# Window attention with a depthwise convolution: the group normalisations in three slots, their arithmetic on GpSimd, and a new order on ScalarE

**Profiler page.** The page is one execution under the profiler, slowest core; times in us unless marked ns, Lnnn a source line. Parts: engine busy times, 40 slices in busy tenths (PEclk is TensorE's granted clock), DMA queues, the critical chain, the costliest instruction groups (busy, mean ns, idle before and its releaser), DMA issues. The chain is left out here.

```text
span 1100.5 us, 37436 instructions; the slowest of 8 cores (1091.6 to 1100.5 us)
## 1 busy us (share of the span) xinstructions
PE 915.1 (83%) x15696; PEld 708.6 (64%) x15696; DVE 872.6 (79%) x2032; ACT 726.6 (66%) x1435; POOL 647.1 (59%) x725
## 2 busy tenths in 40 slices
PE   2699998999989897989989897989988997985108
PEld 1477876776767666777667666777666776763104
DVE  3356676879888998889888998889887997887870
ACT  0466665767767776777757875787767885874430
POOL 0544443567646775667756775667656775675350
PEclk9999999989989999999989998999989998997559
DMA  7300002000310003000300003000000100000010
GB/s 201 112 3 2 3 11 82 17 18 25 103 32 11 25 25 114 22 19 25 112 24 10 26 25 114 23 18 28 23 22 11 39 11 26 22 26 24 36 54 29
DMA packets 18168, 42.77 MB, mean 39 GB/s; under 512 B 2896, under 2 KB 15440, under 8 KB 17104
## 3 DMA queue, kind: packets, MB, share of 16 engines
q1 hardware_dynamic: 16400, 39.00, 10.8%
q10 hardware_dynamic: 1600, 1.37, 0.5%
HBM read 20.64 MB, written 19.73 MB: 37 GB/s over the span
## 5 line engine op out<-in xcount | busy, mean ns | idle before, releaser
L878 POOL TENSOR_TENSOR yt<-yt,prod 128x448 f32<-128x448 f32 (+1 forms) x240 | 253.2, 1055 | 200.4 <-ACT prod L745 182.2
L1167 DVE SCALAR_TENSOR_TENSOR psC<-x1m,weff,psC 128x392 f32<-128x392 f32 (+1 forms) x434 | 272.5, 628 | 7.5 <-ACT psC L721 5.4
L849 POOL TENSOR_TENSOR sT<-sT,mx 128x392 f32<-128x392 f32 x192 | 160.4, 844 | 105.3 <-DVE mx L983 102.3
L856 POOL TENSOR_TENSOR P<-P,rc 128x392 f32<-128x392 f32 x192 | 161.2, 851 | 57.9 <-DVE rc L997 56.6
L388 PE MATMUL psR<-xn,wm 128*128 128x400 f32 x384 | 169.8, 525 | 11.9 <-POOL xts L865 8.9
L388 PE MATMUL psO<-om,wm 128*128 128x392 f32 x256 | 124.2, 570 | 47.9 <-DVE ots L1004 47.1
L465 PE MATMUL psO<-PT,V 49*32 49x49 f32 x6144 | 108.8, 209 | 46.3 <-ACT PT L701 45.1
L465 PEld LDWEIGHTS psO<-PT,V 49*32 49x32 f32 x6144 | 81.9, 108 | 95.1 <-ACT PT L701 79.3
L691 ACT ACTIVATE P<-sT 128x392 f32<-128x392 f32 x192 | 102.0, 531 | 62.3 <-POOL sT L849 62.1
L976 DVE TENSOR_TENSOR sT<-psS,BM 128x392 f32<-128x392 f32 x192 | 107.4, 559 | 44.1 <-PE psS L409 42.3
L745 ACT ACTIVATE prod<-x1t,weff 128x448 f32<-128x448 f32 (+1 forms) x240 | 138.1, 625 | 0.4
(11 more groups left out here) (110 smaller groups left out, 1843.3 us busy)
## 6 DMA issues: line engine op xcount, KB each, us to landing
Xm<-in_x SPq DMA_DIRECT2D x7, 1568.0 KB, 8.1
out<-ym SPq DMA_DIRECT2D x55, 196.0 KB, 1.9
Xt<-in_x SPq DMA_DIRECT2D x16, 392.0 KB, 10.2
out<-yt SPq DMA_DIRECT2D x23, 224.0 KB, 2.2
Xm<-in_x SPq DMA_DIRECT2D x2, 784.0 KB, 11.7
out<-ym SPq DMA_DIRECT2D x7, 224.0 KB, 1.9
out<-yt SPq DMA_DIRECT2D x7, 140.0 KB, 2.6
out<-Xm SPq DMA_DIRECT2D x2, 224.0 KB, 2.0
```

The costliest lines, as they stand in the source:

```text
L849: TT(v, v, per_window(mx[:, u, :]), ALU.subtract).then_inc(centred, 1)
L856: TT(v, v, per_window(rc[:, u, :]), ALU.mult).then_inc(probs, 1)
L878: TT(acc, acc, product(q, i), ALU.add).then_inc(conv_p, 1)
L1167: v_.scalar_tensor_tensor(out=out, in0=v, scalar=weff[:, n % 2, 0, tap:tap + 1], in1=acc, op0=ALU.mult, op1=ALU.add).then_inc(conv_m, 1)
```

**Starting point.**

| | before |
|---|---|
| median of the runs | 1103.47 us |
| the profiled execution's own time | 1102.33 us |
| span of its slowest core | 1100.5 us |
| granted TensorE clock of that core, mean | 0.935 |
| busy: TensorE | 915.1 us (83%) |
| busy: VectorE | 872.6 us (79%) |
| busy: ScalarE | 726.6 us (66%) |
| busy: GpSimd | 647.1 us (59%) |

**Reference program.**

```python
x = x + window_attention(_gn(x))     # windows of 7 x 7, shifted by 3, 6 heads, relative bias, mask, projection
x = x + depthwise_conv3x3(_gn(x))    # padding SAME, plus a bias

def _gn(v, G=32, eps=1e-5):
    B_, H_, W_, C_ = v.shape
    g = v.reshape(B_, H_, W_, G, C_ // G)
    m = jnp.mean(g, axis=(1, 2, 4), keepdims=True)
    s = jnp.var(g, axis=(1, 2, 4), keepdims=True)
    return ((g - m) / jnp.sqrt(s + eps)).reshape(v.shape)
```

**Patch.** The normalisation of k now takes three slots: statistics gathered (VectorE), first averages and second moments in the next, second averages, deviations, weights and padding in the one after. TensorE writes the averages into a bank of psR, ScalarE copies them out, GpSimd does the arithmetic and the padding. rs, nb1 and nt get two buffers. ScalarE's slot is put in another order, GpSimd's too, the convolution's lags become 14, image 1's input statistics are taken two strips per slot in image 0's slots, and the drain's last bank is psO instead of psC, with another wait ahead of it.

```diff
-LAG_STATS, LAG_NORM, LAG_SCORES, LAG_OUT, LAG_PROJ, LAG_CONV, LAG_TAIL = -10, -1, 1, 2, 3, 12, 13
+LAG_STATS, LAG_NORM, LAG_SCORES, LAG_OUT, LAG_PROJ, LAG_CONV, LAG_TAIL = -11, -1, 1, 2, 3, 14, 14
-        drain_tail = parts(TAIL_DRAIN * TAIL_STEP, TAIL_ROWS - 2, [psR[:, 0, :], psC[:, 0, :]])
+        drain_tail = parts(TAIL_DRAIN * TAIL_STEP, TAIL_ROWS - 2, [psR[:, 0, :], psO[:, 0, :]])
...
# TensorE, slot
-                if closes(*a2):
-
-                    pe.wait_ge(gn[0], upto(GN_DVE[0], a2[0], 8, IMAGES - 1))
-                if closes(*e2):
-
-                    pe.wait_ge(gn[1], upto(GN_DVE[1], e2[0], 9, IMAGES - 1))
...
                 if closes(*e1):
-                    averages(1, e1[0], 0, s, o)
+                    averages(1, e1[0], 0, b)
+                if closes(*e2):
+                    averages(1, e2[0], 1, b)
                 if closes(*a1):
-                    averages(0, a1[0], 0, s, o)
+                    averages(0, a1[0], 0, b)
+                if closes(*a2):
+                    averages(0, a2[0], 1, b)
...
-                if closes(*e1):
-                    averages(1, e1[0], 1, s, o)
-                if closes(*a1):
-                    averages(0, a1[0], 1, s, o)
...
-            pe.wait_ge(conv_m, 8 * ((IMAGES - 1) * STRIPS + MAIN_DRAIN))
+            pe.wait_ge(taken[1], 2 * IMAGES)
...
# ScalarE
+            def take_averages(k, n, i, b):
+
+                if live(*b):
+                    act.wait_ge(qk_done, upto(3, gidx(*b), 3))
+                act.wait_ge(averaged[k], upto(2, n, i + 1, IMAGES - 1))
+                act.wait_ge(gn[k], upto(GN[k], n - 1, GN[k], IMAGES - 1))
+                c0 = ST0 + 8 * k + 4 * i
+                A(avg[:, k, i, :], psR[:, place(*b, 2), c0:c0 + 2], ACT.Copy, scale=1.0 if i else -1.0).then_inc(taken[k], 1)
...
-                act.wait_ge(low_t, upto(1, g - 1, 1))
+                act.wait_ge(low_t, upto(1, g - 2, 1))
...
# ScalarE, slot
-                if live(*m):
-                    normalise(*m, 0)
+                tail = streamed(*c, 2 * TAIL_DRAIN)
                 if streamed(*cm, MAIN_DRAIN):
                     first_tap(*cm)
                 if live(*m):
+                    normalise(*m, 0)
                     normalise(*m, 1)
-                if streamed(*c, 2 * TAIL_DRAIN):
-                    products(*c, c[1] % 2 * 2 + 0)
                 if live(*s):
                     exponentials(*s, 0)
+                if live(*m):
+                    split(*m)
                 if live(*b):
                     evacuate_qk(*b, 0)
+                if live(*o):
+                    evacuate_pt(*o, 0)
                 if live(*s):
                     exponentials(*s, 1)
-                if live(*o):
-                    evacuate_pt(*o, 0)
                 if live(*b):
                     evacuate_qk(*b, 1)
+                if live(*o):
+                    evacuate_pt(*o, 1)
                 if live(*s):
                     exponentials(*s, 2)
-                if live(*o):
-                    evacuate_pt(*o, 1)
...
                 if live(*o):
                     evacuate_pt(*o, 2)
-                if live(*m):
-                    split(*m)
-                if streamed(*c, 2 * TAIL_DRAIN):
-                    products(*c, c[1] % 2 * 2 + 1)
+                if tail:
+                    products(*c, c[1] % 2 * 2 + 0)
...
                 if live(*b):
                     evacuate_v(*b, 1)
+                if tail:
+                    products(*c, c[1] % 2 * 2 + 1)
...
# GpSimd
+            def second_moments(k, n):
+
+                pool.wait_ge(taken[k], upto(2, n, 1, IMAGES - 1))
+                TT(dv[:, k, :], mv[:, k, :, 0], avg[:, k, 0, :], ALU.add).then_inc(gn[k], 1)
+                after(k, n, 1)
+                TT(t2[:, k, :], dv[:, k, :], dv[:, k, :], ALU.mult).then_inc(gn[k], 1)
+                after(k, n, 2)
+                TT(t2[:, k, :], t2[:, k, :], mv[:, k, :, 1], ALU.add).then_inc(gn[k], 1)
...
+                TT(gve[:, k, :], avg[:, k, 1, :], eps[:, :], ALU.add).then_inc(gn[k], 1)
+                after(k, n, 4)
+                TT(rs[:, k, n % 2, :], gve[:, k, :], half[:, :], ALU.pow).then_inc(gn[k], 1)
...
+            def conv_weights(n):
...
+                inverse_deviations(1, n)
+                TT(mfill[:, :], avg[:, 1, 0, :], bp[:, :], ALU.add).then_inc(gn[1], 1)
+                TT(weff[:, p, :, :], cw[:, :, :], rs[:, 1, p, :].unsqueeze(2).to_broadcast([128, 2, 9]), ALU.mult).then_inc(gn[1], 1)
...
+            def pads(n):
+
+                copy = nc.gpsimd.tensor_copy
...
+                copy(x1main(n, 1, R - 2, 1, 3), x1main(n, 1, R - 2, 57, 3)).then_inc(fixed, 1)
+                copy(x1tail(n, 0, 128, 1, C - 2, 1, 3), x1tail(n, 0, 128, 1, C - 2, 57, 3)).then_inc(fixed, 1)
...
# GpSimd, slot
-                if streamed(*c, 2 * TAIL_DRAIN):
-                    add_products(*c, c[1] % 2 * 2 + 0)
+                if streamed(*c1, 2 * TAIL_DRAIN):
+                    add_products(*c1, c1[1] % 2 * 2 + 1)
                 if live(*s):
                     centre(*s, 2)
                     normalise(*s, 0)
-                if streamed(*c, 2 * TAIL_DRAIN):
-                    add_products(*c, c[1] % 2 * 2 + 1)
+                if tail:
+                    add_products(*c, c[1] % 2 * 2 + 0)
...
+                if closes(*e1):
+                    second_moments(1, e1[0])
+                if closes(*a1):
+                    second_moments(0, a1[0])
+                if closes(*a2):
+                    input_norm(a2[0])
+                if closes(*e2):
+                    conv_weights(e2[0])
+                    pads(e2[0])
...
# VectorE, slot
-                if closes(*e1):
-                    norm_mean(1, e1[0])
-                if closes(*a1):
-                    norm_mean(0, a1[0])
...
-                if closes(*e1):
-                    norm_var(1, e1[0])
-                if closes(*a1):
-                    norm_var(0, a1[0])
...
-                if closes(*e1):
-                    norm_finish(1, e1[0])
-                    pads(e1[0])
-                if closes(*a1):
-                    norm_finish(0, a1[0])
```

More of the change, by code:

```diff
@@ L79, in swin_conv_kernel @@
         xn = sb("xn", [128, 2, XN])
-        nt = sb("nt", [TAIL, TOK])
+        nt = sb("nt", [TAIL, 2, TOK])
         xts = sb("xts", [128, 2, XN], f32r)
@@ L123, in swin_conv_kernel @@
         half = sb("half", [128, 2])
+        ones = sb("ones", [128, 2])
+        eps = sb("eps", [128, 2])
         bp = sb("bp", [128, 2])
@@ L135, in swin_conv_kernel @@
         t2 = sb("t2", [128, 2, 2])
-        gme = sb("gme", [128, 2, 2])
+        avg = sb("avg", [128, 2, 2, 2])
         gve = sb("gve", [128, 2, 2])
-        rs = sb("rs", [128, 2, 2])
-        nb1 = sb("nb1", [128, 2])
+        rs = sb("rs", [128, 2, 2, 2])
+        nb1 = sb("nb1", [128, 2, 2])
         mfill = sb("mfill", [128, 2])
@@ L201, in swin_conv_kernel @@
         x1_stats = sem("x1_stats")
+        gathered = [sem("gathered1"), sem("gathered2")]
+        averaged = [sem("averaged1"), sem("averaged2")]
+        taken = [sem("taken1"), sem("taken2")]
         gn = [sem("gn1"), sem("gn2")]
-        gn_pe = [sem("gn1_pe"), sem("gn2_pe")]
-        gn_pow = [sem("gn1_pow"), sem("gn2_pow")]
         fixed = sem("fixed")
@@ L213, in swin_conv_kernel @@
         stored_t = [sem("stored_t0"), sem("stored_t1")]
-        GN_DVE = [9, 15]
+        GN, GATHER = [6, 11], [3, 4]
         FIX = 12
@@ L336, in slot @@
                 m = n + 2
-                if r == 3 and 1 <= m < IMAGES:
+                if r == 2 and 1 <= m < IMAGES:
                     if m == 1:
@@ L508, in project, with averages @@
                 mixed(psO[:, tl, 0:TOK], slice(c0, c0 + 128), om[:, :], ots[:, :], True).then_inc(proj_done, 1)
-            def averages(k, n, i, s, o):
+            def averages(k, n, i, b):
                 src = t2[:, k, :] if i else mv[:, k, :, 0]
[L515 to L521, removed]
+                if i:
+                    pe.wait_ge(gn[k], upto(GN[k], n, 3, IMAGES - 1))
+                else:
+                    pe.wait_ge(gathered[k], upto(GATHER[k], n, GATHER[k], IMAGES - 1))
+                pe.wait_ge(v_out, upto(2, gidx(*b) - 1, 2))
+                pe.wait_ge(qk_out, upto(4, gidx(*b), 1))
                 for tl in range(2):
                     c0 = ST0 + 8 * k + 4 * i + tl
-                    p = psS[:, 2, c0:c0 + 1]
+                    p = psR[:, place(*b, 2), c0:c0 + 1]
                     mm(p, G[:, 0, 128 * tl:128 * tl + 128], src[:, 0:1], start=True, stop=False)
                     last = mm(p, G[:, 1, 128 * tl:128 * tl + 128], src[:, 1:2], start=False, stop=True)
-                last.then_inc(gn_pe[k], 1)
+                last.then_inc(averaged[k], 1)
             def slot(n, r):
@@ L623, in _, with split_weights @@
                 act.dma_start(dst, src).then_inc(consts, 16)
-            act.wait_ge(consts, 16 * CONSTS)
```

(144 more changed lines are left out.)

90 lines of the change are left out of this document (8 added, 82 removed).

**After the run.** Faster: a run takes 4.1% less time than it did.

| | before | after |
|---|---|---|
| median of the runs | 1103.26 us (4 runs) | 1057.83 us (4 runs) |
| ratio, 95% interval | | 0.959 [0.9573, 0.9606] |
| profiled span, slowest core | 1100.5 us | 1056.1 us |
| up to the first strip's attention output | 66.0 us | 60.4 us |
| from there to the 64th (the body) | 942.9 us | 917.9 us |

The change took 45 us off. The lower rows cut each span at VectorE's low part of the attention output, which it computes once per strip. By them 5.6 us fell at the start, 24.9 us in the body and 13.9 us at the end. Some executions run some per cent slower, with cores of one die at a lower clock; the medians hold them all, the ratios leave the slower ones out.

What follows compares the result with a forecast made beforehand. VectorE and TensorE were taken as both nearly full, a strip passing about every 14 us. Sum: 1103.5 - 40 (body) - 3 (ScalarE's order) - 18 (end) = 1042 us, range 1010 to 1072 us.

Steps and rivals of the forecast that it cites:

- The end's gain: After the last attention output: drain 27 us off, two more strips 12 us on, hidden normalisation 3 us back; net 18 us.
- The body: Middle of the run: about 6 us times 7 images, 40 us, plus 3 us for ScalarE's order; 43 us.
- the drain at the end: TensorE's last drain: with the bank freed it runs beside the convolution instead of after it, 27 us off.
- 7 and 2: Body, us saved per image: about 7 for the strip normalising the residual output, an estimated 2 for the input's normalisation.
- two strips of convolution left behind the attention: At the end: the convolution's lag of 14 leaves two more strips after the attention, costing 12 us.
- the hidden normalisation: At the end: normalisation no longer seen gives back some 3 us of the 12 us for two more convolved strips.
- 3 us per image for GpSimd's chain: Body: some 22 small GpSimd instructions, 9 us against 3 to 4 us idle, delay the next centring; 3 us per image.
- ScalarE's order as 3 us of gain: ScalarE's slot: its new order of instructions counted as 3 us off the kernel.
- The side that was feared: GpSimd's small instructions take 20 us, 16 holding up softmax and evacuations in 7 images; near 1130 us; slower 0.10.

**Why the forecast of a gain was right, and where its sum went wrong.**

The forecast was 1042 us, the measured time 1057.83 us: 45 us faster where 61 were forecast. The end's gain (13.9 us where 18 were forecast) was right in kind and nearly in size. The body, from the first strip's attention output to the last one's, gained 24.9 us where 43 were forecast, and that sum was right in kind only.

**What made the kernel faster.** Three parts show. First, the drain at the end, TensorE's convolution of the last rows, now runs beside VectorE's convolution instead of behind it; with the old bank and the old wait put back the kernel took 1083.06 us, so this is 25 us of the gain. The forecast had 27 us. Second, VectorE no longer does the normalisations in line: the body fell from 942.9 to 917.9 us. In a middle image the strip that took 17.9 us on the input's normalisation takes 14.8 us, and the sums of eight strips fell from 122.8 us to 119.4 to 122.1 us; in the second image they fell from 123.9 to 113.8 us. Third, 5.6 us fell before the first attention output, which the forecast did not have at all; of what in the start this comes was not tried.

The body's 24.9 us are what is left of a larger gain and a larger loss. With ScalarE's old order put back, and all else of the change kept, the body takes 860.1 us, 82.7 us less than before the change. In a middle image the strips of the two normalisations then take 13.9 us each instead of 22.0 and 17.9, so 8 and 4 us are saved where the forecast counted 7 and 2. ScalarE's new order takes 57.8 us of this away again. So it is in part luck that the forecast lies as near as it does: the saving was put too low, and the cost of ScalarE's order was not seen. GpSimd's new order and the convolution's new lag are in the 82.7 us too and were not tried alone.

**The tail, net.** Forecast: 27 us less, 12 us more for two strips of convolution left behind the attention, 3 us less for the hidden normalisation, 18 us net. Measured from the last attention output to the end: 91.7 to 77.8 us, 13.9 us. Most of the missing 4 us can be read off. VectorE's nine diagonal weights took 5.28 us instead of 3.33 us: beside GpSimd's additions of products some of the nine last as long as these, four of 1.16 us beside additions of 1.13 to 1.19 us after the change, three of 0.80 us beside shorter ones of 0.77 to 0.84 us before it, and the others 0.28 us. And the span ends 4.6 us behind VectorE's last tap where before it ended 2.8 us behind TensorE's last product.

**The step that failed: 3 us per image for GpSimd's chain.** The chain is the run of small GpSimd instructions that make the convolution's weights and the padding. The forecast held that some 22 of them, 0.4 us each and 9 us together, would meet 3 to 4 us of idle time and cost 3 us per image. The chain turned out shorter, 20 instructions in 5.6 us, and yet the strip behind it took 22.3 us where its neighbours take about 14: 8 us. GpSimd's idle time lies in the middle of its slot, where it waits for ScalarE's products (3.15 us in the fifth image, and 3.07 and 3.33 us in ordinary strips before the change), and the chain stands at the end, straight ahead of the next strip's centring. So all of it was delay: the centring started at 556.95 us and could have started at 551.3. ScalarE's first exponential waited 6.26 us for it, and the copy behind it that TensorE needed was held up as long as the centring, some 5.6 us. TensorE idled 5.26 us, and then was granted half its clock, 1.2 GHz, for 9.5 us, which cost another 4.3 us. With the chain moved one slot on, into the place of the idle time, the strip took 13.9 us and the kernel 1017.61 us; with the padding alone moved it took 1020.48 us. This is shown: with ScalarE's new order as it is, 40 us of what the change could have brought went there.

The Trainium skill (TensorE: Matmul & The Clock Gate, Part 1) has the array at 1.2 GHz after idling and at 2.4 GHz when kept busy; the trace agrees with it, 0.50 granted after the gap and 1.00 where there was none.

**The other step: ScalarE's order as 3 us of gain.** It is a loss, and the largest single thing in this change: with ScalarE's slot back in its old order the kernel took 1003.38 us, 54 us less. The loss is that of one move. The change lets GpSimd add the second share of the convolution's products one slot later, so that neither share need be waited for; but ScalarE's new order makes both shares late in the slot, so GpSimd waits for the first one, in all as long as before (186 us, 182 before). With the products alone back in their early places, the wait is 23 us and the kernel takes 1000.35 us. The forecast gave the order 3 us without a reason, and did not ask who takes what ScalarE makes. Most of the loss goes through the chain's stall: a GpSimd that need not wait reaches the chain 2.7 us earlier in its strip, and ScalarE has the products to do while the centring is late. With the chain moved out of the way the new order costs only 13 us more than the old (1017.61 against 1004.22 us). With both the old order and the chain moved the kernel took 1004.22 us, the same as with the old order alone, so the two cures do not add up.

**The side that was feared.** The forecast's way to a slower kernel was this very stall, at 20 us of small instructions and 1130 us. The way was right; it took place with 5.6 us of them. The 16 us between the forecast's 1042 us and the measured time come out, to within 1 us, so: 18 us less than forecast in the body, 4 us less at the end, and 5.6 us at the start on the other side. In the second image the chain held up almost nothing: there GpSimd has no products to wait for yet and reaches the chain 8.6 us behind its first centring instead of 13.2, the next centring started 0.8 us after its maxima were ready, and the strip took 13.5 us.

**What to carry to other kernels.**

Idle time on an engine that is off the critical path pays for new work only if the work stands in the queue where the idle time is; look up, in the timeline, what the next instruction behind the new work feeds. When the order of a producer is changed, go through all that take its results, and when two engines are re-ordered in one change, try each order alone: here ScalarE's order undid GpSimd's and cost 54 us. A gap on TensorE should be priced with the slower stretch behind it: 5.3 us idle took nearly as much again, 4.3 us, and behind gaps of 1.7 us the same strip took 14.8 us where the clock stayed up and as much as 17.6 us where it fell.

**What the runs showed of the hardware.**

GpSimd's small instructions are cheap: 0.20 us for 128x2 elements, 0.23 us for a copy of 64x60, and some 0.28 us from one start to the next in the chain (5.58 us for 20); the power on 128x2 takes 0.70 us. VectorE's small ones are not always so: before the change the product of two 128x2 tiles took 0.82 us in the mean, 0.91 us in the seven images where a GpSimd instruction of 0.96 us ran beside it and 0.16 us in the last, with GpSimd idle. The Trainium skill (SBUF — State Buffer, "SBUF: two separate sides") says that VectorE with two SBUF inputs and GpSimd share a pair of ports that one of them holds for a whole instruction; these rows agree, though no run here varied it alone.

After a gap of 5.26 us TensorE stayed at half its clock for 9.5 us in which it was busy for 9.42 us. Before the change, after a gap of 4.80 us, it was granted half for the next 2.8 us and 0.97 of full clock over the 5.7 us behind them. With the padding alone moved, gaps of 1.70 to 1.73 us, the same in six strips, were followed by the lower clock in four of them and not in the other two.
